# A fused two-layer graph network: new order of the work, narrower score maxima, an earlier load of one input slice

## What was changed

- The batches' input `x_t` comes in three DMAs (batch 0; batch 1; batches 2 and 3) where it came in two (batch 0; the rest). The biases' load is issued later, ahead of `rows`. One of 11 opening matmuls of `keep_busy` is gone.
- `split_biases` runs on VectorE inside the program, between `reduce_max(2, 1, 1)` and `normalize(0)`; it ran before the first `reduce_max`.
- The parts of the maxima of even and odd heads share one 128-column tile: 4 transposes a batch where there were 8, a copy of 256 columns where there were 512. A constant matrix `sel` picks the parts in `scores_t`, whose matmuls are 256 columns wide, twice as many.
- The last norm is in two steps: `centre` waits for the mean alone, `finish` for the inverse deviation.
- All three long lists are in another order. ScalarE's list has 3 `gelu_table` and 3 `exp_table` where it had 4 of each.

```diff
                 sp.dma_start(cols[:], a["cols"]).then_inc(cols_in, 16)
-                sp.dma_start(bias_rest[:].rearrange("p n d -> p (n d)"), a["biases"]).then_inc(biases_in, 16)
-                sp.dma_start(x_t[:, 1:B, :], a["x_t"][:, N:B * N].rearrange("d (b i) -> d b i", i=N)).then_inc(
-                    x_in[1], 16)
+                sp.dma_start(x_t[:, 1, :], a["x_t"][:, N:2 * N]).then_inc(x_in[1], 16)
+                sp.dma_start(x_t[:, 2:B, :], a["x_t"][:, 2 * N:B * N].rearrange("d (b i) -> d b i", i=N)).then_inc(
+                    x_in[2], 16)
...
                 sp.dma_start(w_late[:, 0:W_2], a["w_late"][:, 0:W_2]).then_inc(late_in[0], 16)
+                sp.dma_start(bias_rest[:].rearrange("p n d -> p (n d)"), a["biases"]).then_inc(biases_in, 16)
...
-                    by_head = row_max[:, p].rearrange("p c g j -> p c j g")
-                    nc.gpsimd.tensor_copy(max_parts[:, p, :, :, :, 0], by_head).then_inc(max_first, 1)
+                    nc.gpsimd.tensor_copy(max_parts[:, p, :, :, 0:2], row_max[:, p]).then_inc(max_first, 1)
...
-                value_weights(); split_max(0); spread_a(); hide(); split_max(1); split_max(2); split_max(3)
+                value_weights(); split_max(0); spread_a(); split_max(1); hide(); split_max(2); split_max(3)
...
-                    for j in range(2):
-                        for c in range(NC):
-                            last = nc.tensor.transpose(max_bank(b)[:, N * j + 128 * c:N * j + 128 * c + 128],
-                                                       max_parts[:, b % 2, c, j].rearrange("p g k -> p (g k)"),
-                                                       identb[:])
+                    for c in range(NC):
+                        last = nc.tensor.transpose(max_bank(b)[:, 128 * c:128 * c + 128],
+                                                   max_parts[:, b % 2, c].rearrange("p g k -> p (g k)"), identb[:])
...
-                    for g in range(4):
-                        two = slice(32 * g, 32 * g + 32)
-                        nc.tensor.matmul(banks[g], heads_qk[b][two, 2, 128 * c:128 * c + 128],
-                                         heads_qk[b][two, 0:2, :].rearrange("p j i -> p (j i)"), start=True, stop=False)
-                    for g in range(4):
-
-                        two = slice(32 * g, 32 * g + 32)
-                        last = nc.tensor.matmul(banks[g], ones_bf[two, :], max_t[b][two, :, :].rearrange(
-                            "p j i -> p (j i)"), start=False, stop=True)
+                    for j in range(2):
+                        for g in range(4):
+                            two = slice(32 * g, 32 * g + 32)
+                            nc.tensor.matmul(banks[g][:, N * j:N * j + N], heads_qk[b][two, 2, 128 * c:128 * c + 128],
+                                             heads_qk[b][two, j, :], start=True, stop=False)
+                        for g in range(4):
+                            two = slice(32 * g, 32 * g + 32)
+                            last = nc.tensor.matmul(banks[g][:, N * j:N * j + N], sel[two, j, :], max_t[b][two, :],
+                                                    start=False, stop=True)
...
-                keep_busy(11)
+                keep_busy(10)
                 project(0); project(1); scores(0, 0); project(2); scores(0, 1); project(3); scores(1, 0)
-                make_values(0); scores(1, 1); sum_odd(); turn_max(0); make_values(1); scores_t(0, 0); make_values(2)
+                make_values(0); sum_odd(); scores(1, 1); make_values(1); turn_max(0); make_values(2); scores_t(0, 0)
+                make_values(3)
...
-                def finish(b):
+                def centre(b):
+
                     dve.wait_ge(mean_done[3], b + 1)
-                    dve.wait_ge(std_done[3], b + 1)
...
+                def finish(b):
                     dve.wait_ge(scaled, b + 1)
+                    dve.wait_ge(std_done[3], b + 1)
...
-                    statistics(3, 2); norm(3, 2); statistics(1, 3); finish(1); statistics(2, 3); finish(2)
-                    statistics(3, 3); finish(3)
+                    reduce_max(1, 1, 0); keep_values(1); reduce_max(1, 1, 1); keep_values(2); keep_values(3)
+                    mask(0, 0); mask(0, 1); keep_more_values(more); mask(0, 2); reduce_max(2, 0, 0); mask(0, 3)
+                    reduce_max(2, 0, 1); reduce_max(2, 1, 0); spread_denominators(0, more); reduce_max(2, 1, 1)
+                    split_biases(); normalize(0); mask(1, 0); mask(1, 1); statistics(0, 0); reduce_max(3, 0, 0)
...
                 reduce_max(0, 0, 0); reduce_max(0, 0, 1); reduce_max(0, 1, 0); reduce_max(0, 1, 1)
-                reduce_max(1, 0, 0); reduce_max(1, 0, 1); keep_values(0); check_codes(); reduce_max(1, 1, 0)
+                reduce_max(1, 0, 0); reduce_max(1, 0, 1); check_codes(); keep_values(0)
```

More of the change, by code:

```diff
@@ L36 @@
 COL_TAKE = COL_SCALE + 2
-NCOLS = COL_TAKE + 2
+COL_SEL = COL_TAKE + 2
+NCOLS = COL_SEL + 2
 ROW_G, ROW_B = 0, 1
@@ L99, in build @@
         wv, bvb = sb("wv", [128, R + 1, D]), sb("bvb", [128, R + 1, D])
-        ones_bf = sb("ones_bf", [128, 128], BF16)
+        ones_bf, sel = sb("ones_bf", [128, 128], BF16), sb("sel", [128, 2, 128], BF16)
         x_t = sb("x_t", [128, B, N])
@@ L112, in build @@
         row_max = sb("row_max", [128, 2, NC, 4, 2])
-        max_parts = sb("max_parts", [128, 2, NC, 2, 4, 32], BF16)
-        max_t = L("max_t", [128, 2, N], BF16)
+        max_parts = sb("max_parts", [128, 2, NC, 4, 32], BF16)
+        max_t = L("max_t", [128, N], BF16)
         probs, probs_one = sb("probs", [128, 2, QUADS, 1024]), sb("probs_one", [128, QUADS, 1024])
@@ L139, in build @@
         odd_junk = probs_one[:, 0:2, :].rearrange("p q i -> p (q i)")
-        x_in = sems("x_in", 2)
+        x_in = sems("x_in", 3)
         early_in, cols_in, adj_in_sem, wv_in, bv_in, bv_more_in, biases_in, rows_in, gw_in = (sem(n) for n in (
@@ L144, in build @@
         late_in = sems("late_in", 2)
-        const_ready, ones_ready, pads_ready = (sem(n) for n in ("const_ready", "ones_ready", "pads_ready"))
+        const_ready, ones_ready, pads_ready, sel_ready = (sem(n) for n in (
+            "const_ready", "ones_ready", "pads_ready", "sel_ready"))
         q_bias_ready, proj_mm, qk_ready, v_mm, v_ready, vw_ready, base_ones = (sem(n) for n in (
@@ L209, in split_max @@
                         pool.wait_ge(maxt_mm, b - 1)
-                    by_head = row_max[:, p].rearrange("p c g j -> p c j g")
-                    nc.gpsimd.tensor_copy(max_parts[:, p, :, :, :, 0], by_head).then_inc(max_first, 1)
+                    nc.gpsimd.tensor_copy(max_parts[:, p, :, :, 0:2], row_max[:, p]).then_inc(max_first, 1)
                     pool.wait_ge(max_first, b + 1)
-                    nc.gpsimd.tensor_tensor(max_parts[:, p, :, :, :, 1], by_head, max_parts[:, p, :, :, :, 0],
+                    nc.gpsimd.tensor_tensor(max_parts[:, p, :, :, 2:4], row_max[:, p], max_parts[:, p, :, :, 0:2],
                                             ALU.subtract).then_inc(max_split, 1)
@@ L228, in spread_a @@
                 def spread_a():
-                    pool.wait_ge(cols_in, 16)
                     for n in range(2):
@@ L242, in _ @@
                 nc.gpsimd.tensor_copy(identb[:], ident[:]).then_inc(const_ready, 1)
-                nc.gpsimd.memset(max_parts[:].rearrange("p b c j g k -> p (b c j g k)"), 0.0).then_inc(pads_ready, 1)
+                nc.gpsimd.memset(max_parts[:].rearrange("p b c g k -> p (b c g k)"), 0.0).then_inc(pads_ready, 1)
                 nc.gpsimd.memset(gw[:, :, D + 1:WHC], 0.0).then_inc(pads_ready, 1)
+                pool.wait_ge(cols_in, 16)
+                nc.gpsimd.tensor_copy(sel[:], cols[:, COL_SEL:COL_SEL + 2].rearrange(
+                    "p (j o) -> p j o", o=1).broadcast_to([128, 2, 128])).then_inc(sel_ready, 1)
                 pool.wait_ge(pads_ready, 2)
-                value_weights(); split_max(0); spread_a(); hide(); split_max(1); split_max(2); split_max(3)
+                value_weights(); split_max(0); spread_a(); split_max(1); hide(); split_max(2); split_max(3)
             @block.scalar
@@ L267, in max_copy @@
                     act.wait_ge(maxt_mm, b + 1)
-                    nc.scalar.copy(max_t[b][:].rearrange("p j i -> p (j i)"), max_bank(b)[:, 0:2 * N]).then_inc(maxt_ready, 1)
+                    nc.scalar.copy(max_t[b][:], max_bank(b)[:, 0:N]).then_inc(maxt_ready, 1)
                 def exp_unit(b, q):
@@ L338, in _ @@
                 act.wait_ge(const_ready, 2)
-                keep_qk(0); keep_qk(1); keep_qk(2); count_odd(); keep_qk(3); max_copy(0); exp_unit(0, 0)
-                exp_unit(0, 1); exp_unit(0, 2); exp_unit(0, 3); max_copy(1); inverse_denominators(0); keep_prepared()
-                exp_unit(1, 0); exp_unit(1, 1); exp_unit(1, 2); inverse_std(0, 0); exp_unit(1, 3); keep_turned(0, 0)
+                keep_qk(0); keep_qk(1); keep_qk(2); keep_qk(3); count_odd(); max_copy(0); exp_unit(0, 0)
```

(134 more changed lines are left out.)

## What the kernel has to compute

```python
# layer 0: attention with relations, 8 heads of 16, then a feed-forward of 512
q, k = heads(x @ Wq + bq), heads(x @ Wk + bk)
attn = softmax(q @ k.T / 4, axis=-1)
out = sum((attn * (adj == r)) @ heads(x @ Wv[r] + bv[r]) for r in range(4))
x = ln(x + out @ Wo + bo) * g1 + beta1
x = ln(x + gelu(x @ W1 + b1) @ W2 + b2) * g2 + beta2
# layer 1: two graph-attention hops, then a feed-forward of 512
def gat(h, W, a):
    Wh = h @ W
    e = leaky_relu(Wh @ a[:128] + (Wh @ a[128:]).T, 0.2)
    return softmax(where(adj > 0, e, -9e15), axis=1) @ Wh
h = ln(x + gat(gat(x, W1, a1), W2, a2)) * g_ln1 + b_ln1
out = ln(h + relu(h @ w_ff1 + b_ff1) @ w_ff2 + b_ff2) * g_ln2 + b_ln2
```

## Baseline

| | us |
|---|---|
| median of 3 runs (lowest to highest) | 126.91 (126.41 to 127.20) |
| the profiled execution, own time | 127.05 |
| its span on core 0, the slowest | 125.2 (cores: 123.7 to 125.2) |
| TensorE busy on core 0 | 110.7 (88%) |
| VectorE busy | 91.8 (73%) |
| ScalarE busy | 83.3 (67%) |
| GpSimd busy | 12.8 (10%) |
| mean granted TensorE clock, cores | 0.987 to 0.998 |

### One profiled run, no edit

One profiled execution on the slowest core, in us unless ns is written; L12 is line 12 of the kernel. 1 busy time (PEld: TensorE's weight loads), 2 busy tenths in 40 slices (PEclk: granted clock), 3 DMA queues, 4 the chain that ended last, 5 costly groups with the idle time before them and its releaser, 6 DMA issues.

```text
span 125.2 us, 2498 instructions; the slowest of 8 cores (123.7 to 125.2 us)
## 1 busy us (share of the span) xinstructions
PE 110.7 (88%) x948; PEld 78.1 (62%) x948; DVE 91.8 (73%) x250; ACT 83.3 (67%) x181; POOL 12.8 (10%) x24
## 2 busy tenths in 40 slices
PE   6929899989999999999999999894999899999910
PEld 6915654545554556446565789774866789898800
DVE  0484999899978995899989135855889689943470
ACT  4045931660668759967689999799888976765410
POOL 6000099900010001000000000000000000000000
PEclk9999999999999999999999999999999999999999
DMA  2997794000000000000000000000000000011011
GB/s 65 130 303 158 156 246 165 2 0 5 0 0 3 5 0 0 5 3 0 0 5 0 0 0 5 0 0 0 3 0 0 0 0 8 0 42 42 5 42 52
DMA packets 2453, 4.54 MB, mean 36 GB/s; under 512 B 387, under 2 KB 1798, under 8 KB 2310
## 3 DMA queue, kind: packets, MB, share of 16 engines
q1 hardware_dynamic: 2438, 4.34, 14.0%
HBM read 3.82 MB, written 0.52 MB: 35 GB/s over the span
## 4 chain that ended last, share of the span: by engine, by line
PE 63%; DVE 15%; ACT 10%; DMA 5%; issue 3%; SPq 1%; DVEq 0%
PE bank L456 9%; PE pair L533 7%; DVE row_max L646 7%; PE pair L546 6%; PE pair L437 6%; DMA x_t<-in_x_t 5%; PE pair L412 5%; PE bank L533 3%; DVE probs_one L664 3%; PE bank L546 3%; PE pair L514 3%; ACT hid L315 2%; PE pair L578 2%; PE pair L584 2%; PE pair L496 2%
## 5 line engine op out<-in xcount | busy, mean ns | idle before, releaser
L664 DVE SCALAR_TENSOR_TENSOR probs_one<-adj_in,probs 128x1024 f32<-128x1024 int32 x16 | 19.2, 1216 | 3.0 <-ACT probs L275 3.0
L646 DVE TENSOR_REDUCE row_max<-pair 128x4 f32<-128x1024 f32 x16 | 18.9, 1219 | 2.5 <-PE pair L412 2.4
L275 ACT ACTIVATE probs<-pair 128x1024 f32<-128x1024 f32 x16 | 16.0, 1022 | 6.5 <-PE pair L442 6.5
L546 PE MATMUL pair<-w_late,hid 128*128 128x128 f32 x96 | 13.0, 281 | 0.0
L533 PE MATMUL pair<-heads_qk,w_late 128*128 128x256 f32 x48 | 12.4, 384 | 0.4 <-ACT heads_qk L294 0.4
L546 PEld LDWEIGHTS pair<-w_late,hid 128*128 128x128 f32 x96 | 11.7, 191 | 0.9
L315 ACT ACTIVATE hid<-pair,cols 128x256 f32<-128x256 f32 x24 | 9.8, 473 | 3.0 <-PE pair L533 3.0
L456 PE MATMUL bank<-probs,v_base 128*32 128x256 f32 x128 | 10.2, 388 | 0.6 <-DVE v_one L638 0.5
L412 PE MATMUL pair<-heads_qk 32*128 32x256 f32 x128 | 9.2, 399 | 0.9 <-DVE row_max L646 0.7
L456 PE MATMUL bank<-probs_one,v_one 128*16 128x256 f32 x128 | 9.9, 379 | 0.0
L734 DVE BATCH_NORM_STATS2 stat<-pair 128x6 f32<-128x128 f32 x24 | 5.9, 289 | 4.9 <-PE pair L546 3.5
(11 more groups left out here) (129 smaller groups left out, 211.8 us busy)
## 6 DMA issues: line engine op xcount, KB each, us to landing
adj_in<-in_adj_t SPq DMA_DIRECT2D x1, 1024.0 KB, 8.4
w_late<-in_w_late SPq DMA_DIRECT2D x1, 768.0 KB, 15.6
w_late<-in_w_late SPq DMA_DIRECT2D x1, 512.0 KB, 12.4
out_t<-result SPq DMA_DIRECT2D x4, 128.0 KB, 1.8
x_t<-in_x_t SPq DMA_DIRECT2D x1, 384.0 KB, 6.2
wv<-in_w_v SPq DMA_DIRECT2D x1, 256.0 KB, 9.8
bvb<-in_bv SPq DMA_DIRECT2D x2, 128.0 KB, 13.2
x_t<-in_x_t SPq DMA_DIRECT2D x1, 128.0 KB, 2.3
```

The lines of the kernel that those rows point to most:

```text
L275: nc.scalar.activation(probs[:, b % 2, q, :], pair[at % 3][:].rearrange("p g i -> p (g i)"), ACT.Exp).then_inc(exp_done, 1)
L546: last = nc.tensor.matmul(X_BANK[b][:, 128 * t:128 * t + 128], hid[b][:, c, 128 * t:128 * t + 128], (w2, wf2)[f][:, c, :], start=False, st ...
L646: nc.vector.tensor_reduce(row_max[:, b % 2, c, 2 * half:2 * half + 2, :].rearrange("p g j -> p (g j)"), pair[at % 3][:].rearrange("p g (j ...
L664: nc.vector.scalar_tensor_tensor(out=heads(probs_one[:, q, :]), in0=code, scalar=1.0, in1=src, op0=ALU.is_equal, op1=ALU.mult).then_inc(ma ...
```

## Timing with the edit

The kernel now needs 6.0% more time.

| | before | after |
|---|---|---|
| median of 4 runs (lowest to highest), us | 126.80 (126.41 to 127.20) | 134.46 (133.38 to 135.22) |
| ratio, 95% interval | | 1.060 (1.051 to 1.068): slower |
| profiled execution, own time / span, us | 127.05 / 125.2 | 133.38 / 131.6 |
| spans of the cores, us | 123.7 to 125.2 | 126.3 to 131.6 |
| granted TensorE clock of the cores | 0.987 to 0.998 | 0.966 to 0.989 |

The forecast was 124.7 us, faster; the kernel became 7.7 us slower.

The account below looks back on a forecast made before the run. TensorE, busy 110.7 of 125.2 us, was taken to set the time almost throughout. Sum: 126.9 - 0.7 + 0.8 - 0.2 - 1.5 - 0.6 = 124.7 us, within 122.4 to 126.9 us.

Parts of the forecast that it names:

- way to a slower time, 129.1 us: Split delays batch 1's masks by 2.98 us, broadcast holds the start, middle wait stays; slower by over 1%: chance 0.12.
- Start: Kernel's opening: batch 1 loaded alone starts first scores about 2 us sooner; the bias broadcast takes most back, 0.7 us kept.
- Bias split: From 20 to 38 us: the 2.98 us split moves into VectorE's busy stretch with 1.6 us of room; charged 0.8 us.
- Maxima: Each batch's maxima: four transposes fewer, one opening matmul fewer, against more and shorter transposed-score matmuls; minus 0.2 us in all.
- Middle: At 87.7 us: TensorE's 1.69 us wait for ScalarE shrinks through two fewer table loads and the new order; minus 1.5 us.
- Tail: Kernel's end: last centring no longer waits 0.67 us for ScalarE's inverse deviation; minus 0.6 us.

## Review

### Why the forecast of a gain was wrong

**The main cause.** The change also swapped two steps in GpSimd's list: `hide()`, one 7.09 us instruction that reads the adjacency, went behind `split_max(1)`. It started at 24.33 us instead of 17.22, and so ran beside VectorE's first mask, which reads two SBUF tensors. That mask stood, 4.05 us instead of 1.22, TensorE idled 3.39 us behind it, and on seven of the eight cores its granted clock then fell from 2.4 to 1.2 GHz (mean 0.79 to 0.89 from 24 to 40 us, on core 3 1.00). With that swap alone undone the changed kernel took 126.8 us instead of 134.5 (two runs; a ratio to the kernel before of about 1.004 instead of 1.060); with that swap alone made in the kernel before, it took 4.7% longer. The prediction had no term for it: it went through the lists of TensorE, ScalarE and VectorE and passed over GpSimd's, 10% busy, although the diff shows the swapped line, and it had none for the clock, which made the larger part of the loss. Its way to a slower time, 129.1 us, rested on the bias split, not on this. The missing term for the moved GpSimd step, with the wait and the clock behind it, is the step that failed.

**The size of the loss in parts**, all from ratios to the kernel before, of 126.8 us:

| part | from | us |
|---|---|---|
| half clock after TensorE's two waits | changed kernel 1.060, with the waits filled by dummy matmuls 1.028 | +4.0 |
| the collision's own delay | that kernel 1.028, with `hide()` early and only the first wait filled 1.006 | +2.8 |
| bias split inside the busy stretch | `hide()` early, first wait filled 1.006, the same with the split back at the start 0.998 | +1.0 |
| all the rest of the change | 0.998 | -0.3, within noise |

The intervals of the ratios leave about 1.2, 0.6, 0.5 and 0.4 us of play in the four parts. The first two together, 6.8 us, agree with the 7 us that undoing the swap returned.

**The clock.** The prediction took the clock before, 0.987 to 0.998, as given. It fell after two waits: 1.85 us for the bias broadcast on core 0, after which the value matmuls took 1.93 us where they had taken 1.13, and the 3.4 us behind the mask. The wait for the broadcast was followed by half clock on three cores (waits of 1.36 to 1.85 us), but not on a fourth that waited 1.58 us; with `hide()` early a core waited 2.66 us there and its clock stayed at 1.00, and filling this wait then gained nothing (126.9 us against 126.8). So how the 4.0 us divide between the two waits is not shown, nor what decides on which core the clock falls. The same 3.4 us wait was followed by half clock on core 0 (0.57 from 30 to 34 us) and by none on core 3 (1.00); with its two falls core 0 ended at 131.6 us, core 3 at 126.3. The metric is the slowest of eight cores, so one such core is enough. The Trainium skill, "TensorE: Matmul & The Clock Gate", Part 1, says that the throttled state is the default and activity releases it; the filled waits agree, with all clocks at 0.988 or above in the profiled execution.

**Start, "2 us sooner, of which 0.7 stays".** The 2 us were over-sized, and of the 0.7 us nothing shows. The first scores began at 8.68 us instead of 9.87 on core 0, and over the eight cores at 8.2 instead of 9.0 (medians). The 2 us were read from core 0, whose load wait of 2.25 us was the longest; the others had 1.9 us or less. The bias broadcast, in at 15.83 us on core 0, held the first value matmul at 16.75 us against 16.32 before, as the prediction said it would. By the first mask no gain is left: it began at 22.9 us before and at 23.1 us with `hide()` early and the first wait filled (medians of the eight cores, 23.64 and 23.45 us on the latest core). The new order puts one more copy of values ahead of that mask, so this does not say what the earlier load alone is worth.

**Bias split, charge 0.8 us.** Right: 1.0 us, give or take 0.5, measured by putting the split and its load back.

**Maxima, -0.2 us.** About right and too small to matter: in the chain of waits a unit of transposed scores takes 1.07 + 0.22 us before and 0.65 + 0.11 + 0.43 + 0.11 after; the copy fell from 0.58 to 0.37 us. The transposes fell from four to two a batch (16 and 8 in the traces), not by four a batch as the prediction and the list of changes have it; that takes them from 0.38 to 0.28 us a batch, 0.4 us in all.

**Middle, -1.5 us.** The wait did go: TensorE is idle 1.2 us from 79 to 100 us, before it was 3.1. But from 20 to 38 us the new order idles it 1.9 us where the old one idled 0.85, with the split and the collision out of the way, so a net 0.8 us of TensorE's time stays, not 1.5. Whether the saved table loads or the new order removed the wait is not separated. The prediction counted the wait that the new order removes and none that it adds.

**Tail, -0.6 us.** The centring ran beside ScalarE's inverse deviation, and from the last mean to the last result it took 1.3 us instead of 1.9. But the end waits for the last output store, and that wait grew: 2.3 to 3.2 us over the eight cores, with the split back at the start, where it was 1.7 to 2.2 us before (medians 2.8 and 2.0). So the tail kept none of its 0.6 us. The four stores now come within 8.1 us, before within 13.6; that this is why is not tested.

### What to carry to other kernels

Read every engine's list in a diff, the nearly idle one first: a long GpSimd instruction that reads SBUF is to be kept away from VectorE operations with two SBUF inputs, while VectorE's reductions out of PSUM ran beside it at their usual 1.21 us here. A term read from one core, as the 2.25 us at the start, is to be compared with the other seven before it goes into a sum. Where TensorE must wait early in a kernel, price the clock after the wait as well as the wait; here the clock after two waits cost 4.0 us, and the collision's own delay 2.8, and a few dummy matmuls in the two waits kept the clock. When an order removes a wait on the last-ending chain, count the waits of the stretch before it in the same sum.

### What the hardware showed that was not expected

- A mask that meets `hide()` ends 5.58 us after `hide()` began whether it started 0.62 or 1.53 us into it (4.96 and 4.05 us long). GpSimd's recorded 7.09 us is longer than it holds VectorE up, which is until about 4.4 us.
- It works the other way too: with `hide()` early, a GpSimd copy and a subtraction of 128x16 during the masks took 0.88 and 1.08 us; clear of them they took 0.20 and 0.22 (core 6). The mask reads neither of their tiles. Timeline of core 6 of that kernel:

```profile
24.53 0.88 POOL L213 CAST max_parts<-row_max 128x16 bf16<-128x16 f32 x1
...
25.49 1.08 POOL L215 TENSOR_TENSOR max_parts<-row_max,max_parts 128x16 bf16<-128x16 f32 x1
```

- Eleven dummy matmuls in two waits, with the waits' causes left in place, brought the ratio from 1.060 to 1.028.
